# The low part of one half chunk made by VectorE ahead of the routing mask, in place of GpSimd

## What was changed

The subtraction that makes the low part of the second half of chunk 0 is taken out of GpSimd's program, and VectorE does it right after that of the first half, ahead of `route(1)`. Its operands, its shape and its semaphore are the same.

```diff
@@ block.gpsimd
             ge.tensor_copy(chi[:, 0, 0, :, :], c0_raw[0]).then_inc(chi0_ready[0], 1)
             weights_low(0)
-            ge.wait_ge(chi0_ready[1], 1)
-            ge.tensor_tensor(clo[:, 0, 1, :, :], c0_raw[1], chi[:, 0, 1, :, :].bitcast(F32), ALU.subtract)\
-              .then_inc(clo0_ready[1], 1)
             weights_low(1)
@@ block.vector
-            ve.wait_ge(chi0_ready[0], 1)
-            ve.tensor_tensor(clo[:, 0, 0, :, :], c0_raw[0], chi[:, 0, 0, :, :].bitcast(F32), ALU.subtract)\
-              .then_inc(clo0_ready[0], 1)
+            for h in range(2):
+                ve.wait_ge(chi0_ready[h], 1)
+                ve.tensor_tensor(clo[:, 0, h, :, :], c0_raw[h], chi[:, 0, h, :, :].bitcast(F32), ALU.subtract)\
+                  .then_inc(clo0_ready[h], 1)
             ve.wait_ge(set_zero, 3)
             for part in range(1, 6):
                 route(part)
```

## The program it belongs to

```
x = _layernorm(x + attn(x))        # scores masked to top-k of sigmoid(x @ Wr + br), softmax, @ Wo
x = _layernorm(x + xattn(x, ctx))  # k = ctx @ Wk.T + bk ; v = ctx @ Wv.T + bv ; 16 heads of 16
x = _layernorm(x + ffn(x))         # ternary weights, quantised activations
```

## Baseline

| | before |
|---|---|
| time, median of 2 runs | 99.38 us (99.27 to 99.48) |
| the profiled execution's own time | 99.5 us |
| its span on the slowest core (core 4) | 97.7 us (cores 96.5 to 97.7) |
| PE busy | 90.0 us, 92% |
| DVE busy | 62.7 us, 64% |
| ACT busy | 55.5 us, 57% |
| POOL busy | 19.3 us, 20% |
| chain that ended last | PE 80%, issue 10%, DVE 3%, POOL 2%, ACT 2% |

### One profiled run, no edit

One profiled execution on the slowest core, in us unless ns is written; L12 is line 12 of the kernel. 1 busy time (PEld: TensorE's weight loads), 2 busy tenths in 40 slices (PEclk: granted clock), 3 DMA queues, 4 the chain that ended last, 5 costly groups with the idle time before them and its releaser, 6 DMA issues.

```text
span 97.7 us, 3680 instructions; the slowest of 8 cores (96.5 to 97.7 us)
## 1 busy us (share of the span) xinstructions
PE 90.0 (92%) x1614; PEld 70.2 (72%) x1614; DVE 62.7 (64%) x153; ACT 55.5 (57%) x99; POOL 19.3 (20%) x25
## 2 busy tenths in 40 slices
PE   5999999999999999999999999999999899988800
PEld 2354798899879988798788778899988755435700
DVE  5104885956341616669728799998797585877660
ACT  4103493795559968875765976885785620019200
POOL 7993690410066200000000000000000000350020
PEclk9999999999999999999999999999999999999995
DMA  0999999999981000000000000000000000000001
GB/s 13 318 226 315 284 289 284 359 330 358 276 272 48 0 10 0 0 7 0 7 0 7 7 0 7 0 7 7 0 7 0 7 0 0 0 0 7 0 0 47
DMA packets 2879, 8.54 MB, mean 87 GB/s; under 512 B 447, under 2 KB 1071, under 8 KB 2608
## 3 DMA queue, kind: packets, MB, share of 16 engines
q1 hardware_dynamic: 2792, 8.25, 27.2%
q10 hardware_dynamic: 72, 0.06, 0.2%
HBM read 8.20 MB, written 0.11 MB: 85 GB/s over the span
## 4 chain that ended last, share of the span: by engine, by line
PE 80%; issue 10%; DVE 3%; POOL 2%; ACT 2%; POOLq 1%; DVEq 0%; ACTq 0%
PE SC L617 16%; PE SC L622 13%; PE SC L653 13%; PE A L676 10%; PE SC L700 6%; PE A L622 5%; PE A L617 3%; POOL small L967 2%; PE SC L461 2%; ACT P L849 1%; PE A L521 1%; PE A L694 1%; PE A L688 1%; PE SC L531 1%; PE SC L576 1%
## 5 line engine op out<-in xcount | busy, mean ns | idle before, releaser
L849 ACT ACTIVATE P<-SC,mbias,mscale 125x896 f32<-125x896 f32 (+1 forms) x25 | 25.3, 1066 | 11.1 <-PE SC L653 11.1
L1154 DVE TENSOR_SCALAR P<-P 125x896 f32<-125x896 f32 (+1 forms) x25 | 15.2, 608 | 11.3 <-ACT P L849 11.2
L967 POOL TENSOR_TENSOR small<-small,neg_half 128x1 f32<-128x1 f32 x4 | 2.2, 556 | 58.3 <-DVE small L1218 50.6
L653 PE MATMUL SC<-qbd,kst 32*125 32x112 f32 x384 | 13.7, 279 | 0.0
L676 PEld LDWEIGHTS A<-P,v 125*32 125x32 f32 x768 | 10.5, 110 | 3.3 <-issue 2.2
L676 PE MATMUL A<-P,v 125*32 125x56 f32 x768 | 12.4, 214 | 0.4 <-ACT v L814 0.3
L653 PEld LDWEIGHTS SC<-qbd,kst 32*125 32x125 f32 x384 | 11.6, 183 | 1.1 <-ACT P L849 0.2
L700 PE MATMUL SC<-warm_w 128*128 128x512 bf16 x37 | 10.8, 454 | 1.1 <-DVE warm_w L1036 1.1
L700 PEld LDWEIGHTS SC<-warm_w 128*128 128x128 bf16 x37 | 4.0, 112 | 6.4 <-issue 2.5
L622 PE MATMUL SC<-wv_hi,chi 128*125 128x256 f32 x36 | 7.6, 300 | 0.0
L978 DVE TENSOR_TENSOR clo<-craw,chi 128x1000 fp32r<-128x1000 f32 x5 | 6.2, 1230 | 1.5 <-ACT chi L825 1.5
(11 more groups left out here) (196 smaller groups left out, 144.8 us busy)
## 6 DMA issues: line engine op xcount, KB each, us to landing
craw<-in_ctx_in SPq DMA_DIRECT2D x5, 500.0 KB, 8.4
up_raw<-in_w_up SPq DMA_DIRECT2D x1, 1024.0 KB, 13.8
down_raw<-in_w_down SPq DMA_DIRECT2D x1, 1024.0 KB, 16.1
rl<-in_rows_late SPq DMA_DIRECT2D x1, 640.0 KB, 8.5
first_sb<-in_first SPq DMA_DIRECT2D x1, 512.0 KB, 3.8
wo<-in_w_o SPq DMA_DIRECT2D x2, 256.0 KB, 9.8
half<-in_values SPq DMA_DIRECT2D x1, 506.0 KB, 6.7
wk_raw<-in_w_k SPq DMA_DIRECT2D x1, 256.0 KB, 7.5
```

The lines of the kernel that those rows point to most:

```text
L653: mm = te.matmul(S[rg][0:CT, n:n + PAIR], kst[b][rows_g, r, CT * (i + h):CT * (i + h) + CT], qbd[rows_g, b, r, :, :], start=h == r == 0, s ...
L849: se.activation(o[:, g, :], S4[0:CT, g, n:n + HQ], ACT.Exp, bias=mbias[:, t:t + 1], scale=mscale[:, t:t + 1]).then_inc(p2_exp, 1)
L967: ge.tensor_tensor(o, of, power[:, :], ALU.pow).then_inc(pow_done, 1)
L1154: ve.tensor_scalar(part, part, EXP_MAX, EXP_MIN, ALU.min, ALU.max).then_inc(p2_clip, 1)
```

## A guess before measuring

The prediction took TensorE's own queue to bound the kernel where the change acts; 99.38 us plus 0.45 us for TensorE's stall at the mask products gave 99.8 us, 8 times in 10 between 99.4 and 100.3 us.

## On the chip

The edit cost 0.53% of the run time.

The changed kernel took 100.03 us (median of 22 runs), the kernel before 99.55 us (median of 21 runs taken beside them). The ratio is 1.0053, 95% interval 1.0033 to 1.0073: half a per cent slower, some 0.5 us.

A forecast was written before the change was run, and what follows sets the result against it.

The forecast's parts named there:

- The routing steps move by 0.59 us.: On VectorE ahead of the mask: the added subtraction moves the nine routing steps by 0.59 us.
- The mask is then 0.59 us later.: On VectorE after the routing steps: the mask is ready at about 15.33 us in place of 14.74 us.
- nothing is won by GpSimd's relief: On GpSimd: its low part, ready at 13.44 us, and the earlier weight subtraction were not waited for, so no gain.
- TensorE then stands still for 0.4 us: At the mask products: they begin at about 15.45 us, not 15.06 us; TensorE idles about 0.4 us, perhaps 0.1 more.
- The softmax moves with TensorE and nothing is won back.: After the mask products: softmax and the TensorE chain behind it end 0.4 to 0.5 us later.
- The way to the other side: Other cores' value pieces, perhaps waiting for GpSimd's low part, run on and hide the mask's delay: not slower, 99.3 us.
- A clock that falls after the gap.: After TensorE's idle gap at the mask products: a falling clock would make the time 100.5 us or more.

## Looking back

### Why the prediction was right

The time: 99.8 us was forecast, 0.45 us above a time before of 99.38 us, with 99.4 to 100.3 us around it. Measured were 100.03 us beside 99.55 us for the kernel before, 0.48 us more, and a ratio of 1.0053 (1.0033 to 1.0073). The mechanism was right; that the size came so near is in part luck, as the points below show: the terms that were summed up came to 0.37 us, and something outside the sum added to it.

The main cause of the outcome is the one forecast: the 0.58 us that VectorE's second subtraction adds ahead of the routing steps makes the routing mask late, and TensorE, whose queue has the mask products next, stands still for it. On the slowest core of the profiled execution the mask products began 4.04 us behind the start of the key matrix `kbd`, before 3.67 us, and TensorE's new wait for the mask is 0.3 us. Behind the mask products the order and the durations are as before, so nothing gives the time back: VectorE's last instruction in the chain that ended last began 84.14 us behind `kbd`, before 83.76 us, and `kbd` to the end of the span took 86.83 us in place of 86.47 us, averaged over the cores. Three measurements carry it. Adding 1.83 us of other work to VectorE at that place, with GpSimd as before, moved the mask products by 1.53 us and took the kernel from 99.65 to 102.22 us (a core at full clock ended its work 1.55 us later; the rest of the loss came with a lower clock on single cores, as below). Taking one routing round of 0.56 us out of the changed kernel brought it back to 99.61 us, the kernel before beside it at 99.65 us. With the second half's subtraction left out altogether, so that GpSimd was relieved and VectorE's queue there stayed as before, it took 99.59 us.

Point by point:

- *The routing steps move by 0.59 us.* 0.58 us on the profiled core.
- *The mask is then 0.59 us later.* It was 0.47 us. Here the step "nothing is won by GpSimd's relief" failed in a small way. In the kernel before the mask instruction took 0.28 to 0.57 us on the eight cores, and on each it ended 0.04 or 0.05 us behind the end of GpSimd's second weight subtraction, `wk_lo`, which makes the low part of the key weights: it had been held. After the change `wk_lo` is long done and the instruction takes 0.18 us, on all eight. The relief gave back 0.11 us on core 4, which the row of before showed (0.29 us for 64x56 values) without my asking why.
- *TensorE then stands still for 0.4 us, with a hand-off of 0.1 us from mask to TensorE, and perhaps 0.1 us more until it is under way again.* It stood still for 0.3 us: the mask came 0.12 us sooner than forecast, and the hand-off took 0.15 us, some 0.03 us more. About 0.07 us was lost in getting under way: before, the mask products began 0.06 us ahead of the end of the last value piece (14.99 and 15.05 us), and behind an idle stretch this overlap is gone. Together that is the 0.37 us, where 0.4 to 0.5 us was forecast.
- *The softmax moves with TensorE and nothing is won back.* So it was. The key pieces behind the mask products took 2.93 us, before 2.94 us, and the turning of the exponentials began 3.96 us behind the mask products in both kernels.
- *The way to the other side, other cores' value pieces waiting for GpSimd's low part before.* No core of the kernel before had such a wait in the trace; what differed between them was VectorE, whose first subtraction took up to 0.97 us where GpSimd was at work.
- *A clock that falls after the gap.* It did not in the changed kernel, whose granted clock was 1.00 from 15 to 30 us on all cores. With three extra sums on VectorE, after a stall of 1.46 us, it did on one core, at a cost of 1.4 us, and not on others.
- *Left out of the sum:* delays that GpSimd's weight subtractions cause on single cores. One of them was there before, but TensorE's slack hid part of it: where VectorE's first subtraction took 0.3 us longer beside GpSimd's first weight subtraction, `wv_lo` (the low part of the value weights), the mask products began only 0.2 us later (3.85 to 3.88 us behind `kbd` in place of 3.67 us). In the changed kernel the slack is used up and the delay comes through whole: on core 2 of the profiled execution the first subtraction took 1.14 us in place of 0.67 us, and the mask products began at +4.52 in place of +4.04. The other is new: VectorE's second subtraction can be delayed by `wk_lo`. In one execution of the changed kernel with one routing round less both came together on one core, whose pair took 3.48 us. With `wk_lo` held behind the pair the ratio was 1.0036 (1.0019 to 1.0052), near the 0.36 us of the profile. The rest of the 0.53% fits these single cores, whose slowest makes the time, but the intervals do not prove it.

The subtractions that held each other up are instructions of different engines that each read two tensors in SBUF. The Trainium skill, "SBUF — State Buffer", section "Who interferes with whom", says that a VectorE instruction with two SBUF inputs contends with a GpSimd instruction that reads SBUF, and that whoever starts first keeps the shared ports for its whole length. By that rule a VectorE subtraction that finds GpSimd's running waits for its end, and the trace agrees: on the core whose pair took 3.48 us, GpSimd's first weight subtraction began 0.04 us ahead of the pair and ran 1.28 us, and each of VectorE's two subtractions ended 0.55 us behind the end of one of GpSimd's. The same section of the Trainium skill lists `tensor_scalar` among the operations that can take both ports in a fast mode, which fits the mask instruction that ended 0.04 or 0.05 us behind `wk_lo` on all eight cores of the kernel before.

### What to carry to other kernels

An instruction moved off an engine that nobody waited for wins next to nothing (here 0.11 us at the mask); count instead what stands behind its new place in the queue, here nine routing steps and a mask that TensorE needed within 0.3 us. Compare such small shifts from a fixed event on the same core: between the two profiled executions the start of `kbd`, ahead of every changed instruction, moved by 0.28 us on core 4 and by 1.15 us on core 3, and the effect was 0.37 us. And when an instruction takes longer than its size says, look at what the other engine on the same ports ended just then.

### What the runs showed of the hardware

- VectorE and GpSimd subtractions with two SBUF inputs do not run side by side: the later one waits out the other. A VectorE subtraction of 0.67 us took 0.97 us, 1.14 us and 1.79 us where GpSimd's had begun 0.85, 0.68 and 0.04 us ahead of it, and ended 0.53 to 0.55 us behind GpSimd's each time. The other way round a GpSimd subtraction of 1.27 us that began while VectorE's was running took 1.54 to 1.56 us. A pair on VectorE took 1.26, 1.55, 1.73 or 3.48 us. Two delays in a row on one core were the surprise: GpSimd's next subtraction got in ahead of VectorE's second.
- A mask of 64x56 values on VectorE took 0.18 us free and 0.28 to 0.57 us where it ended just behind a GpSimd subtraction.
- With three extra sums on VectorE a stall of TensorE of 1.46 us was followed on core 1 by a granted clock of 0.50 for over 3 us, and on core 4 of the same execution the clock stayed at 1.00 after a stall of the same length; it did so after a wait of 1.76 us on core 0 too. Stalls of 0.3 to 0.8 us never did it in the profiled execution of the changed kernel.
